# Banded attention with a routed feed-forward: the maxima products of a step go ahead of its scores on TensorE

## The chip, the cores and the metric

The kernel runs on one core of a Trainium2 chip. The metric is the device time in microseconds of that core; the kernel before has a median of 239.28 us over 3 runs. Five engines work side by side, each through its own list of instructions in order: TensorE (PE in the profile, with PEld for its weight loads), VectorE (DVE), ScalarE (ACT), GpSimd (POOL) and SyncE (SP). They meet only at semaphores.

## The reference

```python
xn = _layernorm(x, axis=-1)                       # x: 4 x 512 x 128
s = _L0_attn_ref(xn, Wq, Wk, Wv, Wo)
g = _silu(_L0_ffn_ref(xn, centroids, ln_g, ln_b, w1, b1, w2, b2))
x = x + s * g

# attention: 16 heads of 8, band of +-128 positions
q, k, v = (heads(Wq), heads(Wk), heads(Wv))
attn = jnp.einsum('bhqd,bhkd->bhqk', q, k) * SCALE
band = jnp.abs(idx[:, None] - idx[None, :]) <= WINDOW      # WINDOW = 128
attn = softmax(where(band, attn, -inf))
out = jnp.einsum('bhqk,bhkd->bhqd', attn, v)               # then out @ Wo.T

# feed-forward: each token goes to its nearest of 8 experts
assign = jnp.argmax(x @ centroids.T, axis=1)
alpha = sigmoid(affinity of the chosen expert)
h = relu(_layernorm(xs, ln_g[e], ln_b[e]) @ w1[e].T + b1[e])
ye = xs + h @ w2[e].T + b2[e]
out = alpha * ye + (1.0 - alpha) * xs
```

## The kernel before

The attention is cut into 16 units (batch times four groups of heads; four heads of a unit are worked on side by side), and each unit into 4 steps, one for each tile of 128 keys. That makes 64 steps `t` (`STEPS`). With `u, kt = divmod(t, 4)`, the first and the last step of a unit (kt 0 and 3) have scores 256 queries wide, the two in the middle (kt 1 and 2) 384, because of the band. The feed-forward of all tokens is one block ahead of step 32 (`FFN_AT`).

TensorE does in a step:

- four **scores** (`score(t, j)`, L564), one for each head j, into a ring of three banks. Score n waits until the exponential of score n-3 is done (`exp_done`). A 97th row of the operands brings in the negated maximum of each query, so the first score of a unit waits for that row (`m_placed`), which a DMA writes.
- three, in some steps four, **maxima products** (`maxima_item(n)`, L541), of a unit that comes later: q times k once more, for VectorE to reduce to a maximum for each query (`maxima`, L814). They have a ring of three banks of their own (`s_max`). Each unit has 12 of them: the first two and the last two are pairs of small matmuls, 2 x 192 or 2 x 256 wide, the other eight one matmul 320 wide. The first of a unit also waits for its q and k (`q_placed`, `k_placed`).
- at most one **task**, ahead of the fourth score (ahead of the second in step 2): a projection, a transpose, or `max_t` (L593), which turns the maxima of a unit around.
- the **outputs** (`weighted(t - 2)`, L580): four matmuls with the masked exponentials of the step two before.

ScalarE takes the exponential of each score (`exponentials`, L1145), and copies between them: `copy_pv` (L1154) in the third step of every second unit, ahead of that step's exponentials; the copy of `max_t` (L1166), and its DMA (`place_m`, L1194) behind the first exponential. VectorE reduces the maxima products. GpSimd masks two tiles of each step (L1343, L1349). The order of all of this is written out by hand in loops over t and j; there is no scheduler. Four maxima products stand in steps 0 to 3, 17, 19, 21 and 23, three in the other steps below 56, none from step 56 on. Steps 8, 10, 12, 14, 15, 20, 29, 30, 31, 39, 42, 45, 46, 47, 49, 50, 54 and 55 have three and no task.

Of the kernel before, what the change touches and what calls it, by code (L numbers as in the profile page):

```python
# [42 lines left out]
def build(nc, x, w_attn, small, w_ffn, b2, ident_in, out):  # L43
# [50 lines left out]
    def q_tiles(kt):  # L94
        return max(0, kt - 1), min(QT, kt + 2)
# [4 lines left out]
    def item_of(n):  # L100
        u, i = divmod(n, ITEMS)
        if i < 2:
            return u, i, (0, 1)
        if i >= ITEMS - 2:
            return u, NB - ITEMS + i, (0, 1)
        return u, 2 + (i - 2) // 2, ((i - 2) % 2,)

    def item_keys(block):
        return max(0, QB * block - P), min(S, QB * (block + 1) + P)

    def first_item(t):
        return FIRST + PER_STEP * t + min(t, 4) + min(max(0, (t - FFN_AT // 2) // 2), AHEAD - FIRST - 4)
# [34 lines left out]
    TURN_BANK = (4, 5, 7, 6, 7, 6)  # L147
    UNROLLED = 10
    assert TURNS == 6 and len({t for t, _, _ in tasks if t >= 0}) == len(tasks) - 1
    number = {(kind, arg): m for m, (_, kind, arg) in enumerate(tasks)}  # L150
    END = STEPS + LAG

# [3 lines left out]
    def tasks_at(t):  # L156
        return [(kind, arg) for at, kind, arg in tasks if at == t]

    with ExitStack() as ctx:
# [199 lines left out]
        def st_bank(n):  # L359
            return ST + n % RINGS if n < ST_MORE else ST + n % (2 * RINGS)  # L360
# [7 lines left out]
        def k_placed_in(b):  # L368
            return k_placed[b % 2], 16 * 3 * ((b + 1) // 2)

        def q_placed_in(pair):
            r = pair % (QRING // 2)
            return q_placed[r], 16 * 12 * (pair // (QRING // 2) + (r > 0))
# [109 lines left out]
        def _(pe):  # L483
# [35 lines left out]
            def maxima_item(n):  # L519
                u, block, head_pairs = item_of(n)  # L520
                b, g, r = u // G, u % G, u % QRING
                lo, hi = item_keys(block)
                w = hi - lo
                if n % ITEMS == 0:
                    if u == 0:
                        pe.wait_ge(qd_done[0], 2)
                        pe.wait_ge(qd0_dve, 2)
                    elif u < DIRECT:
                        pe.wait_ge(qd_done[u], 4)
                    else:  # L530
                        pe.wait_ge(*q_placed_in(u // 2))
                    if b == 0:
                        pe.wait_ge(kd_done, u + 1)
                    else:
                        pe.wait_ge(*k_placed_in(b))
                if n == first_item(FFN_AT) + 1:
                    pe.wait_ge(y_copied, NS)
                if n >= RINGS:
                    pe.wait_ge(s_max, n - RINGS + 1)
                for i, h2 in enumerate(head_pairs):  # L540
                    mm = nc.tensor.matmul(ps[:, SM + n % RINGS, w * i:w * (i + 1)],  # L541
                                          qst[0:96, r, block, 2 * h2:2 * h2 + 2, :],
                                          kst[0:96, b % 2, g, lo:hi], start=True, stop=True)
                mm.then_inc(s_full, 1)

            def score(t, j):
                u, kt = divmod(t, QT)
                b, g = u // G, u % G
                n = 4 * t + j
                lo, hi = q_tiles(kt)  # L550
                if n == ST_MORE:
                    pe.wait_ge(s_max, ITEMS * UNITS)
                if kt == 0 and j == 0:
                    pe.wait_ge(m_placed[u % QRING], 16 * (u // QRING + 1))
                    if u % G == 0 and b < 2:
                        pe.wait_ge(kst_ones, b + 1)
                if n < 2:
                    pe.wait_ge(kd_done, 3 + n)
                if n == 2:
                    pe.wait_ge(lo_done, 1)  # L560
                if n >= RINGS:
                    ahead = RINGS if n < ST_MORE + 2 * RINGS else 2 * RINGS
                    pe.wait_ge(exp_done, n - ahead + 1)
                nc.tensor.matmul(ps[:, st_bank(n), 0:P * (hi - lo)], kst[0:97, b % 2, g, P * kt:P * (kt + 1)],  # L564
                                 qst[0:97, u % QRING, P // QB * lo:P // QB * hi, j, :], start=True, stop=True).then_inc(st_full, 1)

            def weighted(t):
                u, kt = divmod(t, QT)
                b, g = u // G, u % G
                lo, hi = q_tiles(kt)  # L570
                pe.wait_ge(p_masked, t + 1)
                if t == 0:
                    pe.wait_ge(v_done, 1)
                    pe.wait_ge(xnT_done, B)
                elif kt == 0 and g == 0:
                    pe.wait_ge(misc_empty, emptied("values", b))
                if kt == 0 and g % 2 == 0 and u >= 2:
                    pe.wait_ge(pv_copied, u // 2)
                for j in range(4):
                    mm = nc.tensor.matmul(ps[32 * j:32 * j + 32, PV, P * lo:P * hi],  # L580
                                          lhs_v(b, kt, g, j), probs[:, t % RING, j, 0:P * (hi - lo)],
                                          start=(kt == 0 and g % 2 == 0),
                                          stop=(kt == QT - 1 and g % 2 == 1), skip_group_check=True)
                mm.then_inc(pv_done, 1)
# [74 lines left out]
            def feed_forward():  # L659
                pe.wait_ge(exp_done, 4 * FFN_AT)  # L660
                pe.wait_ge(s_max, first_item(FFN_AT))
                pe.wait_ge(zs_in, 16)
                turn_z(0)
                turn_z(1)
                for t in range(FFN_AT - LAG, FFN_AT):
                    weighted(t)
                hidden(0, 0)
                pe.wait_ge(misc_empty, sum(at < FFN_AT for at, _, _ in tasks))
                turn_z(2)
                pe.wait_ge(*scaled(7))  # L670
                for j in range(UNROLLED):
                    hidden(j + 1, (j + 1) % 2)
                    output(j, j % 2)
                    if j == 0:
                        pe.wait_ge(pv_copied, FFN_AT // QT // 2)
                        turn_z(3)
                    if j == 5:
                        pe.wait_ge(*scaled(11))
                        turn_z(4)
                    if j == 6:  # L680
                        pe.wait_ge(*scaled(15))
                        turn_z(5)
                pe.wait_ge(*scaled(19))
                pe.wait_ge(*scaled(NS - 1))
                with pe.Fori(UNROLLED // 2, NS // 2) as i:
                    hidden(2 * i + 1, 1)
                    output(2 * i, 0)
                    hidden(2 * i + 2, 0)
                    output(2 * i + 1, 1)
                score(FFN_AT, 0)  # L690
                maxima_item(first_item(FFN_AT))
                output(NS - 1, (NS - 1) % 2)
# [43 lines left out]
            for t in range(END):  # L736
                if t == FFN_AT:
                    feed_forward()
                more = t < MAX_STEPS


                for j in range(4):
                    if j == (1 if t == SECOND_ROW_AT else 3):
                        for kind, arg in tasks_at(t):
                            task(kind, arg)
                    if t < STEPS and (t, j) != (FFN_AT, 0):
                        score(t, j)
                        if more and first_item(t) + j < first_item(t + 1):
                            maxima_item(first_item(t) + j)
                if LAG <= t < STEPS + LAG and not FFN_AT <= t < FFN_AT + LAG:  # L750
                    weighted(t - LAG)

# [746 lines left out]
```

## Time and profile before

| | |
|---|---|
| median of 3 runs | 239.28 us (239.12 to 239.51) |
| the profiled execution | 238.06 us, of which the span from the first to the last instruction is 236.3 us |
| granted TensorE clock | 0.996 of 2.4 GHz |
| TensorE matmuls busy | 218.7 us (93%), 1743 instructions |
| TensorE weight loads busy | 156.9 us (66%) |
| VectorE busy | 166.4 us (70%) |
| ScalarE busy | 172.2 us (73%) |
| GpSimd busy | 139.0 us (59%) |

Matmuls are pipelined: the duration of one in the profile reaches past the start of the next, so the distance from start to start is what one costs TensorE. A "busy" TensorE may still be one that moves less than it could.

### The profile page before, as it was taken

To read this page: it belongs to the slowest core of one execution; us is meant where nothing else is said; L and a number is where in the kernel's file an instruction comes from. 1 tells how busy PE (TensorE), PEld (TensorE's weight loads), DVE (VectorE), ACT (ScalarE), POOL (GpSimd) and SP (SyncE) were. 2 spreads that over 40 slices of the span, in tenths; PEclk is the share of its full clock that TensorE was granted. 3 is DMA by queue.
4 is the path that set the end of the run, shared out by engine and by line. 5 is a ranking of instruction groups with operands and counts; after the bars stand their busy time and mean duration, and the time that the engine had idled before them with its cause. 6 is when DMAs were issued, how large, how long until landed. Compare 5 with 4: busy or idle time off the path is not lost.

```text
span 236.3 us, 5380 instructions
## 1 busy us (share of the span) xinstructions
PE 218.7 (93%) x1743; PEld 156.9 (66%) x1743; DVE 166.4 (70%) x424; ACT 172.2 (73%) x438; POOL 139.0 (59%) x186
## 2 busy tenths in 40 slices
PE   7689998898999799999999999998999999999973
PEld 7335774565666466776899999985677666675522
DVE  7887876798868987476777766765865776763403
ACT  8656477698777558777877877777787787788851
POOL 6699059543498889345055545565545957884550
PEclk9999999999999999999999999999999999999998
DMA  6999500861323936670011100106932110104101
GB/s 199 309 210 222 144 19 3 124 69 45 98 65 76 131 91 224 181 144 16 0 36 36 36 33 33 44 33 188 165 76 56 28 46 4 44 6 134 46 0 47
DMA packets 31513, 20.44 MB, mean 86 GB/s; under 512 B 13072, under 2 KB 28560, under 8 KB 31488
## 3 DMA queue, kind: packets, MB, share of 16 engines
q1 hardware_dynamic: 29728, 17.43, 32.5%
q0 software_dynamic: 1248, 2.57, 3.6%
q8 instruction: 13, 0.21, 0.4%
q10 hardware_dynamic: 512, 0.13, 0.3%
q14 instruction: 12, 0.10, 0.2%
HBM read 9.74 MB, written 5.13 MB: 63 GB/s over the span
## 4 chain that ended last, share of the span: by engine, by line
PE 69%; DVE 8%; ACT 6%; POOL 4%; DMA 4%; issue 4%; SPq 3%; ACTq 0%; DVEq 0%; POOLq 0%
PE ps L564 15%; PE ps L580 14%; PE ps L541 11%; PE ps L650 9%; PE ps L638 9%; SPq L417 3%; ACT probs L1145 3%; DMA qst<-mT 3%; PE ps L499 2%; PE ps L716 1%; PE ps L503 1%; POOL rstd L1376 1%; PE ps L617 1%; PE ps L656 1%; PE ps L515 1%
## 5 line engine op out<-in xcount | busy, mean ns | idle before, releaser
L1145 ACT ACTIVATE probs<-ps 128x256 f32<-128x256 f32 (+1 forms) x256 | 98.4, 445 | 36.0 <-PE ps L564 33.9
L814 DVE TENSOR_REDUCE mneg<-ps 128x1 f32<-128x320 f32 (+1 forms) x192 | 91.3, 528 | 29.3 <-PE ps L541 28.4
L564 PE MATMUL ps<-qst,kst 97*128 97x256 f32 (+1 forms) x256 | 87.7, 361 | 1.5 <-DMA qst<-mT 0.7
L564 PEld LDWEIGHTS ps<-qst,kst 97*128 97x128 f32 x256 | 47.2, 189 | 36.6 <-ACT probs L1145 20.6
L541 PE MATMUL ps<-kst,qst 96*128 96x320 f32 (+2 forms) x256 | 63.5, 299 | 1.8 <-DVE qst L996 0.8
L1343 POOL TENSOR_SCALAR_AFFINE_SELECT probs<-probs 128x512 f32<-128x512 f32 x48 | 31.3, 652 | 37.0 <-ACT probs L1145 36.4
L541 PEld LDWEIGHTS ps<-kst,qst 96*128 96x128 f32 x256 | 44.7, 190 | 6.7 <-DVE mneg L814 2.3
L580 PE MATMUL ps<-probs,vp 128*32 128x256 f32 (+1 forms) x512 | 47.3, 444 | 0.7 <-POOL probs L1349 0.5
L1349 POOL TENSOR_SCALAR_AFFINE_SELECT probs<-probs 128x512 f32<-128x512 f32 x48 | 31.2, 650 | 18.1 <-ACT probs L1145 18.1
L1354 POOL DMA_INDIRECT f_dram<-ysb,dest x23 | 22.5, 977 | 25.4 <-DVE ysb L925 25.4
L638 PE MATMUL ps<-zT,pool_ws 128*128 (+1 forms) x184 | 24.5, 276 | 0.3 <-ACT khl L1200 0.3
L638 PEld LDWEIGHTS ps<-zT,pool_ws 128*128 128x128 f32 x184 | 22.4, 192 | 0.9 <-issue 0.5
L915 DVE TENSOR_SCALAR khl<-ps,pool_ws 128x128 f32<-128x128 f32 x46 | 14.0, 346 | 8.1 <-PE ps L638 7.5
L580 PEld LDWEIGHTS ps<-probs,vp 128*32 128x32 f32 x512 | 10.3, 108 | 13.4 <-issue 7.8
L1435 POOL DMA_INDIRECT z_dram<-zrow,slot x16 | 15.9, 995 | 3.5 <-issue 3.5
L1200 ACT ACTIVATE khl<-ps,pool_ws 128x128 f32<-128x128 f32 x46 | 14.3, 363 | 1.4 <-issue 0.5
L1208 ACT ACTIVATE qhl<-wall 128x640 f32 x12 | 8.8, 737 | 5.6 <-DVE ysb L925 4.3
L650 PE MATMUL ps<-qhl,khl 128*128 128x128 f32 x96 | 12.8, 276 | 0.0
L1208 ACT ACTIVATE gtmp<-wall 128x640 f32 x12 | 8.8, 737 | 5.0 <-DVE ysb L925 5.0
L910 DVE COPY pool_ws<-wall 128x516 f32 x25 | 10.6, 425 | 1.9 <-PE ps L656 1.0
L650 PE MATMUL ps<-gtmp,khl 128*128 128x128 f32 x88 | 11.7, 276 | 0.1
L650 PEld LDWEIGHTS ps<-qhl,khl 128*128 128x128 f32 x96 | 11.7, 192 | 0.1
(144 smaller groups left out, 244.9 us busy)
## 6 DMA issues: line engine op xcount, KB each, us to landing
wall<-in_w_ffn_dram SPq DMA_DIRECT2D x8, 514.0 KB, 7.7
qst<-qhl SPq DMA_DIRECT2D x84, 32.0 KB
kst<-khl SPq DMA_DIRECT2D x9, 256.0 KB, 5.7
xn<-in_x_dram SPq DMA_DIRECT2D x8, 256.0 KB, 2.8
z_dram<-pool_ws SPq DMA_DIRECT2D x1, 1483.5 KB, 17.1
pool_ws<-z_dram SPq DMA_DIRECT2D x1, 1483.5 KB, 7.6
zrow<-f_dram SPq DMA_DIRECT2D x4, 256.0 KB, 3.5
wall<-in_b_dram SPq DMA_DIRECT2D x1, 512.0 KB, 3.7
```

The costliest lines, as they stand in the source:

```text
L541: mm = nc.tensor.matmul(ps[:, SM + n % RINGS, w * i:w * (i + 1)], qst[0:96, r, block, 2 * h2:2 * h2 + 2, :], kst[0:96, b % 2, g, lo:hi], s ...
L564: nc.tensor.matmul(ps[:, st_bank(n), 0:P * (hi - lo)], kst[0:97, b % 2, g, P * kt:P * (kt + 1)], qst[0:97, u % QRING, P // QB * lo:P // QB ...
L580: mm = nc.tensor.matmul(ps[32 * j:32 * j + 32, PV, P * lo:P * hi], lhs_v(b, kt, g, j), probs[:, t % RING, j, 0:P * (hi - lo)], start=(kt = ...
L638: mm = nc.tensor.matmul(ps[:, 2 * par + c // 2, P * (c % 2):P * (c % 2) + P], stage1[par][:, P * c:P * (c + 1)], zT[:, bass.ds(j * P, P)], ...
L650: mm = nc.tensor.matmul(ps[:, 4 + par, 0:P], hid[par][:, P * c:P * (c + 1)], stage2[par][:, P * c:P * (c + 1)], start=(c == 0), stop=(c == ...
L814: nc.vector.tensor_reduce(dst, src, AX.X, ALU.max, negate=True).then_inc(s_max, 1)
L1145: nc.scalar.activation(probs[:, t % RING, j, 0:P * (hi - lo)], ps[:, st_bank(n), 0:P * (hi - lo)], ACT.Exp, scale=SCALE).then_inc(exp_done, 1)
L1208: nc.scalar.activation(stage2[par], wall_flat[:, bass.ds(e * WW + O_W2, ST2)], ACT.Copy).then_inc(w2_staged, 1)
L1343: last = nc.gpsimd.affine_select(out=v, in_=v, compare_op=ALU.is_ge, fill=0.0, base=0, pattern=[[0, 4], [1, P]], channel_multiplier=-1)
L1349: nc.gpsimd.affine_select(out=v, in_=v, compare_op=ALU.is_ge, fill=0.0, base=0, pattern=[[0, 4], [-1, P]], channel_multiplier=1).then_inc( ...
L1354: nc.gpsimd.indirect_dma_start(out=f_dram, out_offset=bass.IndirectOffsetOnAxis(ap=dest[:, j:j + 1].bitcast(U32), axis=0), in_=ysb[:, j % ...
L1435: nc.gpsimd.indirect_dma_start(out=z_dram, out_offset=bass.IndirectOffsetOnAxis(ap=slot[:, c:c + 1].bitcast(U32), axis=0), in_=zrow[:, c, ...
```

## The change

In each step's loop over j the maxima product now stands ahead of the score with the same j. With M for a maxima product, S for a score, T for the task and W for the outputs, a step of three products was S0 M0 S1 M1 S2 M2 T S3 W and is M0 S0 M1 S1 M2 S2 T S3 W. A step of four was S0 M0 S1 M1 S2 M2 T S3 M3 W and is M0 S0 M1 S1 M2 S2 T M3 S3 W. Nothing is added or removed, and the orders of the other engines are the same.

```diff
@@ -744,9 +744,9 @@
                         for kind, arg in tasks_at(t):
                             task(kind, arg)
                     if t < STEPS and (t, j) != (FFN_AT, 0):
-                        score(t, j)
                         if more and first_item(t) + j < first_item(t + 1):
                             maxima_item(first_item(t) + j)
+                        score(t, j)
                 if LAG <= t < STEPS + LAG and not FFN_AT <= t < FFN_AT + LAG:
                     weighted(t - LAG)
```

TensorE's order in step 29, a step of three products without a task (L541 is a maxima product, L564 a score, L580 the outputs), before:

```order
L564 MATMUL ps<-qst,kst 128x384 [waits exp_done]
L541 MATMUL ps<-kst,qst 128x320 [waits s_max]
L564 MATMUL ps<-qst,kst 128x384 [waits exp_done]
L541 MATMUL ps<-kst,qst 128x320 [waits s_max]
L564 MATMUL ps<-qst,kst 128x384 [waits exp_done]
L541 MATMUL ps<-kst,qst 128x320 [waits s_max]
L564 MATMUL ps<-qst,kst 128x384 [waits exp_done]
L580 MATMUL ps<-probs,vp 32x256 [waits p_masked]
L580 MATMUL ps<-probs,vp 32x256 x3
```

and now:

```order
L541 MATMUL ps<-kst,qst 128x320 [waits s_max]
L564 MATMUL ps<-qst,kst 128x384 [waits exp_done]
L541 MATMUL ps<-kst,qst 128x320 [waits s_max]
L564 MATMUL ps<-qst,kst 128x384 [waits exp_done]
L541 MATMUL ps<-kst,qst 128x320 [waits s_max]
L564 MATMUL ps<-qst,kst 128x384 [waits exp_done] x2
L580 MATMUL ps<-probs,vp 32x256 [waits p_masked]
L580 MATMUL ps<-probs,vp 32x256 x3
```

Three scores with a product behind each and a fourth alone have become three products with a score behind each; the fourth score follows the third at once (the row with x2), and the outputs follow them as before.

TensorE's order in step 9, where unit 4's first product waits for its q and k (k placed by SyncE's DMAs, `q_placed1` the q; L593 is the task `max_t`), before:

```order
L564 MATMUL ps<-qst,kst 128x384 [waits exp_done]
L541 MATMUL ps<-kst,qst 128x192 [waits s_max]
L541 MATMUL ps<-kst,qst 128x192
L564 MATMUL ps<-qst,kst 128x384 [waits exp_done]
L541 MATMUL ps<-kst,qst 128x192 [waits s_max,kd_done,q_placed1]
L541 MATMUL ps<-kst,qst 128x192
L564 MATMUL ps<-qst,kst 128x384 [waits exp_done]
L541 MATMUL ps<-kst,qst 128x256 [waits s_max]
L541 MATMUL ps<-kst,qst 128x256
L593 MATMUL ps<-ident,mneg 16x128 [waits s_max,misc_empty]
L564 MATMUL ps<-qst,kst 128x384 [waits exp_done]
L580 MATMUL ps<-probs,vp 32x256 [waits p_masked]
```

and now:

```order
L541 MATMUL ps<-kst,qst 128x192 [waits s_max]
L541 MATMUL ps<-kst,qst 128x192
L564 MATMUL ps<-qst,kst 128x384 [waits exp_done]
L541 MATMUL ps<-kst,qst 128x192 [waits s_max,kd_done,q_placed1]
L541 MATMUL ps<-kst,qst 128x192
L564 MATMUL ps<-qst,kst 128x384 [waits exp_done]
L541 MATMUL ps<-kst,qst 128x256 [waits s_max]
L541 MATMUL ps<-kst,qst 128x256
L564 MATMUL ps<-qst,kst 128x384 [waits exp_done]
L593 MATMUL ps<-ident,mneg 16x128 [waits s_max,misc_empty]
L564 MATMUL ps<-qst,kst 128x384 [waits exp_done]
L580 MATMUL ps<-probs,vp 32x256 [waits p_masked]
```

The second score of the step, which stood ahead of the product that waits for `q_placed1`, now stands behind it.

TensorE's order in step 32, right behind the last matmuls of the feed-forward (L650), where the product waits until VectorE has taken the last feed-forward tile out of its bank (`y_copied`), before:

```order
L650 MATMUL ps<-qhl,khl 128x128 x3
L564 MATMUL ps<-qst,kst 128x256 [waits exp_done]
L541 MATMUL ps<-kst,qst 128x256 [waits s_max,y_copied]
L541 MATMUL ps<-kst,qst 128x256
L564 MATMUL ps<-qst,kst 128x256 [waits exp_done]
L541 MATMUL ps<-kst,qst 128x320 [waits s_max]
L593 MATMUL ps<-ident,mneg 16x128 [waits s_max,misc_empty]
L564 MATMUL ps<-qst,kst 128x256 [waits exp_done]
```

and now:

```order
L650 MATMUL ps<-qhl,khl 128x128 x3
L541 MATMUL ps<-kst,qst 128x256 [waits s_max,y_copied]
L541 MATMUL ps<-kst,qst 128x256
L564 MATMUL ps<-qst,kst 128x256 [waits exp_done]
L541 MATMUL ps<-kst,qst 128x320 [waits s_max]
L564 MATMUL ps<-qst,kst 128x256 [waits exp_done]
L593 MATMUL ps<-ident,mneg 16x128 [waits s_max,misc_empty]
L564 MATMUL ps<-qst,kst 128x256 [waits exp_done]
```

Here too the score that stood ahead of the waiting product stands behind it.

## Rows read from the trace of the kernel before

**Rows 1.** The page: busy time of each engine, and shares of the chain that ended last.

```profile
PE 218.7 (93%) x1743; PEld 156.9 (66%) x1743; DVE 166.4 (70%) x424; ACT 172.2 (73%) x438; POOL 139.0 (59%) x186
...
PE 69%; DVE 8%; ACT 6%; POOL 4%; DMA 4%; issue 4%; SPq 3%; ACTq 0%; DVEq 0%; POOLq 0%
```

**Rows 2.** Waits of the whole span: engine, line, who released it: us, times, longest.

```profile
PEld ps L564 <- ACT probs L1145: 20.6, 43, 0.8
```

**Rows 3.** Timeline, step 29: start us, us, engine, line, op, idle before.

```profile
105.03 0.45 PE L564 MATMUL ps<-qst,kst 97*128 97x384 f32 x1
...
105.31 0.31 PE L541 MATMUL ps<-kst,qst 96*128 96x320 f32 x1
...
105.46 0.34 PE L564 MATMUL ps<-qst,kst 97*128 97x384 f32 x1
...
105.51 0.49 ACT L1145 ACTIVATE probs<-ps 128x384 f32<-128x384 f32 x1 [0.63 <-PE ps L564]
...
106.05 0.19 PEld L564 LDWEIGHTS ps<-qst,kst 97*128 97x128 f32 x1
...
106.42 0.64 PE L580 MATMUL ps<-probs,vp 128*32 128x256 f32 x8
...
106.99 0.19 PEld L564 LDWEIGHTS ps<-qst,kst 97*128 97x128 f32 x1 [0.41 <-ACT probs L1145]
```

**Rows 4.** Timeline, step 12 (scores 256 wide), ScalarE and TensorE.

```profile
62.09 0.38 PE L564 MATMUL ps<-qst,kst 97*128 97x256 f32 x1
...
62.51 1.28 ACT L1145 ACTIVATE probs<-ps 128x256 f32<-128x256 f32 x4 [0.71 <-PE ps L564]
...
62.97 0.19 PEld L564 LDWEIGHTS ps<-qst,kst 97*128 97x128 f32 x1
...
63.29 0.85 PE L580 MATMUL ps<-probs,vp 128*32 128x384 f32 x8
```

**Rows 5.** Timeline, the fourth score of step 50, behind ScalarE's copy L1154.

```profile
200.93 0.19 PEld L564 LDWEIGHTS ps<-qst,kst 97*128 97x128 f32 x1 [0.36 <-ACT probs L1145]
```

**Rows 6.** Timeline, step 36, the task max_t, the fourth score's load and the outputs.

```profile
169.00 0.27 PE L593 MATMUL ps<-ident,mneg 128*16 128x128 f32 x1
...
169.31 0.16 PEld L580 LDWEIGHTS ps<-probs,vp 128*32 128x32 f32 x8
```

**Rows 7.** The chain that ended last, steps 0 to 3: start us, us, what.

```profile
31.22 0.33 PE ps L564
...
31.58 0.39 ACT probs L1145
...
36.34 2.94 POOL rstd L1376
```

**Rows 8.** Timeline, step 9: TensorE at the wait for q, and ScalarE.

```profile
54.51 0.36 PE L564 MATMUL ps<-qst,kst 97*128 97x384 f32 x1
...
55.45 0.47 PE L541 MATMUL ps<-kst,qst 96*128 96x192 f32 x2 [0.58 <-DMA qst<-qhl]
...
56.16 1.01 ACT L1145 ACTIVATE probs<-ps 128x384 f32<-128x384 f32 x2 [0.76 <-PE ps L564]
...
56.19 0.27 PE L593 MATMUL ps<-ident,mneg 128*16 128x128 f32 x1
```

**Rows 9.** Timeline, the end of step 21 on TensorE.

```profile
86.95 0.42 PE L541 MATMUL ps<-kst,qst 96*128 96x320 f32 x1 [0.15 <-DVE mneg L814]
...
87.30 0.64 PE L580 MATMUL ps<-probs,vp 128*32 128x256 f32 x8
```

**Rows 10.** Timeline, step 32 behind the feed-forward, TensorE and ScalarE.

```profile
157.64 0.36 PE L564 MATMUL ps<-qst,kst 97*128 97x256 f32 x1
...
158.27 0.50 PE L541 MATMUL ps<-kst,qst 96*128 96x256 f32 x2 [0.26 <-DVE ysb L925]
...
158.93 0.77 ACT L1145 ACTIVATE probs<-ps 128x256 f32<-128x256 f32 x2 [0.50 <-PE ps L564]
```

**Rows 11.** Timeline, the first score of step 20 at the wait for its row of maxima.

```profile
83.04 0.39 PE L564 MATMUL ps<-qst,kst 97*128 97x256 f32 x1 [0.69 <-DMA qst<-mT]
```

## Prediction

> **What bounds the kernel now.** I read the page first. TensorE is busy 93% of the span, and PE makes up 69% of the chain that ended last, with no other engine over 8% [rows 1]. So the question is not which engine has too much work, but whether TensorE's own path from one block of outputs to the next gets longer or shorter. The change gives TensorE no instruction more or less, so it can act only through waits: who stands behind a wait that is not over, and who stands ahead of it.
>
> The list of waits comes next. TensorE's weight loads of the scores wait 20.6 us for the exponentials, 43 times [rows 2]. Most of that is waiting under outputs that are still running: in step 29 the load of the next step's first score is put down to an exponential, yet it starts where the outputs end, 0.57 us after they began (106.42 to 106.99) [rows 3]. The timeline of one step shows which wait is real. Step 29 has its first score S0 at 105.03, its exponential at 105.51, lasting 0.49, so to 106.00. The load of the fourth score S3 starts at 106.05, 0.05 behind that end, and the outputs W at 106.42, 0.37 behind the load. From S0 to W are 1.39 us [rows 3]. S3 reuses the bank of S0, so it must wait for S0's exponential. The loop S0, exponential, S3, W ends at the very time at which TensorE would get there by its own work: the slack is nil. Whatever moves S0 back inside its step moves W back.
>
> **The steps of three products without a task.** The order becomes M0 S0 M1 S1 M2 S2 S3 W. S0 now stands behind M0. A product 320 wide costs TensorE 0.15 us from start to start (105.31 to 105.46) [rows 3]; the load that is bared behind the outputs is paid by whoever comes first, and is the same in both orders. So S0 ends 0.15 later, its exponential ends 1.12 instead of 0.97 after the step's start, S3's load starts at 1.17 and W at 1.17 + 0.37 = 1.54, where it was 1.39. Unblocked, the same instructions would still need 1.39. The step loses 0.15 us.
>
> Ten steps with scores 384 wide are of this kind: 10, 14, 29, 30, 42, 45, 46, 49, 50, 54. In 10, 42 and 50 ScalarE copies (L1154) ahead of S0's exponential, and S3 is held by that already: its load in step 50 waits until 200.93 with 0.36 us idle [rows 5]. S0 can come 0.15 later there for nothing. Seven remain: 7 x 0.15 = 1.05 us.
>
> Eight have scores 256 wide: 8, 12, 15, 20, 31, 39, 47, 55. In step 12 S0 is at 62.09, the first of four exponentials that take 1.28 together starts at 62.51, S3's load at 62.97 and W at 63.29 [rows 4]. A quarter of 1.28 is 0.32, and by the step above the release comes 0.05 behind the end: about 62.9, so S3 has some 0.06 us of slack, its last product being a pair. It loses about 0.09. Step 15 has no pair and loses 0.15. Steps 31, 39, 47 and 55 have pairs as M1 and M2, which stretch the way from S0 to S3 by more than 0.1 us more, and lose nothing. Steps 8 and 20 lie ahead of waits for DMAs (below) that swallow it. Together 0.24 us.
>
> At this place a rule of the Trainium skill speaks. S3's load starts 0.05 behind the exponential; it waits with its matmul [rows 3]. The Trainium skill (TensorE: Matmul & The Clock Gate, Step-by-step: what each phase is for) says that the queue pulls weight loads ahead of matmuls in flight, while the matmuls keep their order. By that, the load of S3 would be hidden under S2, and with the 0.06 us from load to matmul in each of seven steps the sum would be 0.4 us smaller. The trace shows the load at the wait, so I don't take this off.
>
> **Steps with a task** keep T between S2 and S3. The shortest is `max_t`: in step 36 it starts at 169.00 together with S3's load, and W comes at 169.31 [rows 6]. There T takes 0.11 us of the distance, and M1 in these steps is a pair; that covers 0.15. All longer tasks cover it well. I take nothing; the lower bound is nothing too, the upper 0.05 in each of eight such steps, 0.4 us.
>
> **Steps of four products** have M3 between T and S3 now, so S3 waits for nothing. Nothing is lost there, except in steps 0 and 21.
>
> **Four places where something stood ahead of a wait.**
>
> - Step 0. S3 follows the task at 31.22, its exponential at 31.58 lets GpSimd start its constants, and this chain runs through the 2.94 us of L1376 at 36.34 [rows 7], then the projections and 21 DMAs of SyncE to the wait in step 9. M3 (320 wide) now stands ahead of S3: +0.15.
> - Step 9. M1 waits until 55.45 for the q of unit 4. S1 ran at 54.51, ahead of it, and ScalarE's next two exponentials, S2 and S3, started at 56.16 [rows 8]. Now S1 stands behind M1. It starts when S2 did, and ScalarE has three exponentials to take from 56.16 on. Spaced 0.4 us (a step's first at 0.49, the next overlap), S3's starts at 56.96. Before, it could start 0.48 behind T (56.19), at 56.67. +0.29, and ScalarE has copies queued behind which end the chain into step 10. TensorE by itself would lose only S1's 0.18.
> - Step 21. M3 waits for VectorE until 86.95, and W follows at 87.30 [rows 9]. VectorE is busy there without a gap, so the wait stays. S3 ran in its shadow and now follows it: M3 0.25 with its bared load, S3 0.31 to W, makes 0.56 instead of 0.35: +0.21.
> - Step 32. S1 ran at 157.64, under the wait of M1 until 158.27; the exponentials of S2 and S3 started at 158.93 and took 0.77, to 159.70 [rows 10]. Now S1 comes at 158.60, behind the pair M1; its exponential starts at about 158.92, and three of 0.3 us each end at about 159.9: +0.2, on ScalarE, which sets this stretch up to step 34.
>
> One place gains. In step 20 the first score waits at 83.04 for its row of maxima, 0.69 us [rows 11]; M0 can now run under that wait. But VectorE's busy stretch up to 86.95 sets the end of step 21, so the gain of 0.2 is swallowed. Products that come earlier also feed VectorE earlier, which costs and gains nothing where it waits for them anyway.
>
> **Sum.** 1.05 + 0.24 + 0.15 + 0.29 + 0.21 + 0.20 = 2.14 us, on the profiled execution's own 238.06 us: 240.2 us, or +0.9%. The median lies 1.22 us above that execution, so I forecast 239.28 + 2.14 = 241.4 us. Its own range is 240.7 to 242.3.
>
> **The rivals.**
>
> - Only the four places lose (0.85 us), since in the steady steps the exponential's delay is met by slack that the one step does not show, for instance a load pulled ahead. 240.1 us. Against it: the 0.05 us between exponential and load. 15%.
> - The loss is larger. S0 might be pushed back by the whole distance of a first instruction behind the outputs, 0.28 us (105.03 to 105.31), not 0.15, because its load isn't hidden under M0: 7 x 0.28, 0.45 for steps 12 and 15, 0.85 for the places, and some 0.09 in eight `max_t` steps, 4.0 us: 243.3 us. Against it: inside a step every load hides under the matmul ahead of it. 10%.
> - The change does nothing measurable: the small losses are taken up by waits on DMAs and on ScalarE later. 239.3 us. 11%.
> - Faster. VectorE gets each step's first product one score earlier, about 0.28 us. If the tasks and products that wait for maxima, and the row of maxima in step 20, lie on the path more than the chain shows, the 0.69 us at 83.04 [rows 11] and the 0.15 us at 86.95 [rows 9] come back, and nothing steady is lost: 238.5 us. It decides if VectorE is late more often than the exponentials are. Against it: VectorE's busy stretch at step 20 starts with work that doesn't come from these products. 8%.
>
> **How the numbers follow.** The forecast has 56%. A measurement of this kernel can tell about 0.2%, that is 0.5 us, from no change. Slower by more than that: 56 + 15 + 10 = 81%; within it: 11%; faster: 8%. The range for 8 in 10 leaves out the faster case, part of no change and the tail above: 239.3 to 242.8 us.
>
> **What would show it.** In the changed trace, a step like 29 must have 1.54 us from its first product to W, with S3's load 0.05 behind the end of the first exponential and about 0.15 us of idle or stretched S3; steps with a `max_t` task must be as long as before; the fourth score of step 50 must be held as before. In step 9, M1 must wait until about 55.6 and three exponentials follow it; in step 32, TensorE must stand idle from about 157.6 to 158.27. If the steady steps are as long as before, the first rival holds. If W comes earlier than 1.39 us anywhere, my account of S3's wait is wrong.

## The result, and the profile after the change

The changed kernel takes 240.85 us (median of 20 runs, 239.66 to 245.0); the kernel before, in the same comparison, takes 239.48 us (20 runs, 238.31 to 244.65). The ratio is 1.0058, with a 95% interval of 1.0040 to 1.0077: the change costs 1.4 us (0.96 to 1.84). I had forecast a loss of 2.14 us and a time of 241.4 us, with 240.7 to 242.3 as the forecast's own range; the time came in near its lower end. Some runs of both kernels fell into a slower state (that of 245.0 us at a granted clock of 0.976), and this ratio and all the others leave such runs out. The direction and most of the places came as forecast. The sum was too large by some 0.7 us: one term was mostly not there, and parts of others were taken back further on. One place was missed.

The page of the changed kernel, profiled execution of 241.15 us: busy times and chain [rows 1]:

```profile
PE 220.4 (92%) x1743; PEld 156.8 (66%) x1743; DVE 165.6 (69%) x424; ACT 171.6 (72%) x438; POOL 139.1 (58%) x186
...
PE 61%; DVE 11%; ACT 7%; SPq 7%; DMA 5%; POOL 4%; issue 4%; ACTq 0%; DVEq 0%; POOLq 0%
```

The work is the same, instruction for instruction. The busy PE grew by 1.7 us all the same, because a short wait between two matmuls counts as busy here: each of the seven steps that lose 0.15 us below shows 0.14 or 0.15 us more of busy PE, and in step 29 the fourth score begins, at 108.04, before the modelled end of the third. In the chain SyncE's queue went from 3% to 7% and DMA from 4% to 5%: that is step 40, the place I missed.

The list of waits (engine, line, releaser: us, times, longest) answers to [rows 2]:

```profile
PEld ps L541 <- DVE mneg L814: 19.4, 36, 0.8
...
PEld ps L564 <- ACT probs L1145: 7.4, 21, 0.8
```

The 20.6 us put down to the exponentials became 7.4, and the waits under VectorE's maxima grew from 2.3 to 19.4 us. Neither is a gain or a loss: most of it is waiting under outputs that still run, and the product's load is now what stands there.

A step without a task, step 29, answers to [rows 3] (start us, us, engine, line, op, idle before):

```profile
106.87 0.42 PE L541 MATMUL ps<-kst,qst 96*128 96x320 f32 x1
...
107.50 0.49 ACT L1145 ACTIVATE probs<-ps 128x384 f32<-128x384 f32 x1 [0.74 <-PE ps L564]
...
108.04 0.19 PEld L564 LDWEIGHTS ps<-qst,kst 97*128 97x128 f32 x1 [0.22 <-ACT probs L1145]
...
108.42 0.64 PE L580 MATMUL ps<-probs,vp 128*32 128x256 f32 x8
```

From the first product to the outputs are 1.55 us, where they were 1.39 and 1.54 were forecast. The exponential ends at 107.99 and the load of S3 starts 0.05 behind it, after 0.22 us of idle time. The outputs follow 0.38 behind the load.

### The profile page after: what moved, and what is told of

Read it like the earlier page. It is cut to its first block, busy times and chain, and to the rows that moved or that the text cites. A ratio compares the mean times of both kernels' runs of the same rounds, so it can differ in the third digit from the quotient of the medians.

```text
span 239.4 us, 5380 instructions
## 1 busy us (share of the span) xinstructions
PE 220.4 (92%) x1743; PEld 156.8 (66%) x1743; DVE 165.6 (69%) x424; ACT 171.6 (72%) x438; POOL 139.1 (58%) x186
## 4 chain that ended last, share of the span: by engine, by line
PE 61%; DVE 11%; ACT 7%; SPq 7%; DMA 5%; POOL 4%; issue 4%; ACTq 0%; DVEq 0%; POOLq 0%
PE ps L541 12%; PE ps L580 11%; PE ps L564 11%; PE ps L638 8%; PE ps L650 8%; SPq L417 7%; ACT probs L1145 3%; DVE mneg L814 3%; DMA qst<-qhl 2%; DMA qst<-mT 2%; PE ps L499 2%; PE ps L503 1%; DMA xn<-in_x_dram 1%; POOL rstd L1376 1%; PE ps L656 1%
## 5 line engine op out<-in xcount | busy, mean ns | idle before, releaser
L564 PE MATMUL ps<-qst,kst 97*128 97x256 f32 (+1 forms) x256 | 79.8, 341 | 2.1 <-DMA qst<-mT 1.2
L541 PE MATMUL ps<-kst,qst 96*128 96x320 f32 (+2 forms) x256 | 69.7, 323 | 2.7 <-DMA qst<-qhl 1.2
L541 PEld LDWEIGHTS ps<-kst,qst 96*128 96x128 f32 x256 | 44.0, 189 | 34.8 <-DVE mneg L814 19.4
L564 PEld LDWEIGHTS ps<-qst,kst 97*128 97x128 f32 x256 | 47.3, 189 | 11.6 <-ACT probs L1145 7.4
L580 PE MATMUL ps<-probs,vp 128*32 128x256 f32 (+1 forms) x512 | 47.3, 444 | 0.7 <-POOL probs L1349 0.5
L580 PEld LDWEIGHTS ps<-probs,vp 128*32 128x32 f32 x512 | 10.3, 108 | 13.5 <-issue 8.1
L650 PE MATMUL ps<-qhl,khl 128*128 128x128 f32 x96 | 12.8, 276 | 0.0
L650 PEld LDWEIGHTS ps<-qhl,khl 128*128 128x128 f32 x96 | 11.7, 192 | 0.1
L650 PE MATMUL ps<-gtmp,khl 128*128 128x128 f32 x88 | 11.6, 275 | 0.0
```

The lines of the kernel that those rows point to most:

```text
L650: mm = nc.tensor.matmul(ps[:, 4 + par, 0:P], hid[par][:, P * c:P * (c + 1)], stage2[par][:, P * c:P * (c + 1)], start=(c == 0), stop=(c == ...
```

## Where the time went, step by step

I compared the kernels by the start of the outputs (L580) of each step. The offset is that start in one kernel less the same start in the kernel before (from its profiled execution). Where the offset grows, time is lost. A column holds the growth over its steps, both ends included, and the last one the offset at the last outputs. All numbers are us.

| kernel | up to step 4 | 5 to 10 | 11 to 18 | 19 to 28 | 29 to 31 | feed-forward to 34 | 35 to 41 | 42 to 53 | 54 to end | end |
|---|---|---|---|---|---|---|---|---|---|---|
| changed | +1.27 | +.26 | +.36 | -.05 | +.33 | -.32 | +.60 | +.55 | +.08 | 3.08 |
| e1_steady_back | +.14 | +.29 | -.03 | +.23 | 0 | -.07 | -.06 | +.06 | +.04 | .60 |
| e2_places_back | +1.20 | +.01 | +.38 | -.21 | +.32 | -.26 | -.03 | +.51 | +.08 | 2.00 |
| e3_first_pair | +.60 | +.01 | +.35 | -.25 | +.33 | -.47 | -.01 | +.48 | +.11 | 1.15 |
| e4_other_pairs | +1.41 | +.27 | +.01 | +.61 | -.01 | +.01 | -.01 | +.04 | 0 | 2.33 |
| e5_half_exp_after | +2.30 | +.12 | 0 | +.47 | -.03 | +.02 | +.24 | -.16 | -.11 | 2.85 |
| e6_half_exp_before | +1.65 | -.14 | -.07 | +.16 | -.07 | -.40 | -.06 | -.41 | -.03 | .63 |
| e7_only_14_32_40 | +1.47 | -.01 | +.16 | +.52 | -.01 | +.34 | +.32 | -.01 | +.01 | 2.79 |
| e8_only_21_29_34 | +1.71 | +.01 | +.03 | +.25 | +.15 | -.39 | -.01 | 0 | 0 | 1.75 |
| e9_copy_later | +.03 | -.29 | +.08 | -.02 | 0 | -.21 | 0 | -.31 | -.07 | -.79 |

Two columns would mislead whoever had only one pair of traces. The first is the opening. In the changed kernel the first score waited for its row of maxima:

```profile
30.44 0.39 PE L564 MATMUL ps<-qst,kst 97*128 97x256 f32 x1 [0.68 <-DMA qst<-mT]
```

In the kernel before it started at 29.16 without a wait. That isn't the change. The kernels e6, e7 and e8 have the order of before there, and they waited too: 0.20, 1.22 and 1.45 us, with the first score at 30.82, 30.62 and 30.87.

Over the ten other traces the column runs from +0.03 to +2.30, with no relation to the order. Seven of them waited for this row, which took 3.8 to 5.1 us in their chains; e4 came late without that wait, from further ahead. The second is the feed-forward. The profiled execution of before has a 0.28 us gap of TensorE at 125.1, ahead of the row `125.36 1.13 PE L650`. None of the other ten traces has it there, and e6 and e9 have before's order in the steps around it. So 0.28 us of the feed-forward's column belong to that one execution of before. With it taken out, e4 and e5 grew by 0.3 us there and e7 by 0.6. Of this, 0.18 to 0.25 is steps 32 and 33 (below). Most of the rest of e7's is one longer wait inside the feed-forward: TensorE stood idle for 0.74 us until 136.95, where before has 0.33 until 134.73. The orders of before (e6, e8, e9) still differ by up to 0.2 us in this column.

## Experiments

All comparisons of time are with runs of the kernel before on the same chip: a median of 238.99 us for the first four, 238.99 again for e9, and one run of 240.14 for e5 to e8.

**e1: the steps of three products without a task put back.**

```diff
+ product_first = t not in (8, 10, 12, 14, 15, 20, 29, 30, 31, 39, 42, 45, 46, 47, 49, 50, 54, 55)
+ if not product_first:
+     score(t, j)
  if more and first_item(t) + j < first_item(t + 1):
      maxima_item(first_item(t) + j)
- score(t, j)
+ if product_first:
+     score(t, j)
```

> The changed kernel, with the score ahead of the product again in the 18 steps of three products and no task (8, 10, 12, 14, 15, 20, 29, 30, 31, 39, 42, 45, 46, 47, 49, 50, 54, 55). Theory (the ring first score - exponential - fourth score - outputs has no slack in these steps, and the places 0, 9, 21, 32 and 40 lose apart from it): step 29 is back at 1.39 us from its first instruction to the outputs, and the offset against the kernel before grows by nothing at 12, 14, 15, 29, 30, 45, 46, 49 and 54, but still at 9, 21, 32 and 40. The steady steps gave the changed kernel about 1.3 us in its profile, so by time about 0.5 us (0.2 to 0.9) above the kernel before. Rival A (TensorE loses wherever two scores stand next to each other, as ps banks or the exponentials bunch): these steps are a third of all, so only a third of the loss goes, and about 1.0 us above before is left. Rival B (the loss is in the opening and the waits for DMAs alone): it stays at 1.4 us.

Measured: 238.76 us, ratio 1.0018 (0.9994 to 1.0041), so +0.4 us (-0.1 to +1.0). In the trace the offset grows by nothing at 12, 14, 15, 29, 30, 45, 46, 49 and 54. It still grows by 0.14 in the opening, by 0.30 over steps 9 and 10, by 0.20 over 20 and 21, and by 0.17 from the product that waits in step 32 to the projection in step 33. All of that the theory had, but step 40 didn't lose (below). Rival B falls by time (1.4 us, outside the interval) and rival A's 1.0 us lies at its edge.

**e2: steps 0, 9, 21, 32 and 40 put back**, by the same edit with `t not in (0, 9, 21, 32, 40)`.

> The changed kernel, with the score ahead of the product again in steps 0, 9, 21, 32 and 40 alone. Theory: the steady steps keep their 0.15 us each (12, 14, 15, 29, 30, 45, 46, 49, 54, some 1.3 us together), the offset no longer grows at 9, 21, 32 and 40, and the opening is 0.14 us shorter unless a DMA is late: by time about 1.1 us (0.8 to 1.4) above the kernel before. Rival B (the opening and the waits for DMAs alone cost): about 0 to 0.3 us above before. Rival A (two scores next to each other): about 1.3 us, as 51 of 56 steps are unchanged, but then with growth spread over all steps.

Measured: 240.42 us, ratio 1.0072 (1.0046 to 1.0098), so +1.7 us (1.1 to 2.3), more than expected; of rival B's 0 to 0.3 nothing is left. The trace has 0.12, 0.15 and 0.15 in steps 12, 14 and 15, and 0.15 in 29 and 30. Steps 45, 46, 49 and 54 have 0.14 or 0.15. Nothing is lost in steps 9 and 40. With before's gap at 125 us taken out, the trace grows by 1.1 us behind the opening, at the lower edge of the interval by time. Part of the difference is in the opening. Its first score came 1.00 us late, at 30.16, and step 4 came 1.20 late, although step 0 has the order of before. The 0.20 comes from step 1, where the fourth product now stands ahead of the fourth score; GpSimd's mask, at 34.22 in the kernel before, waits for that score's exponential:

```profile
35.39 0.64 POOL L1347 TENSOR_SCALAR_AFFINE_SELECT probs<-probs 128x512 f32<-128x512 f32 x1 [0.18 <-ACT probs L1149]
```

So putting step 0 back bought nothing here. The rest of the difference is not shown.

**e3: the product first in the first pair alone**, with `product_first = j == 0`.

> Product ahead of the score in the first pair of each step alone: M0 S0 S1 M1 S2 M2 T S3 M3. The third and fourth score are no longer together. Theory: the first score is still 0.15 us later, so the steady steps lose their 0.15 us each as in the changed kernel; S1 of steps 9 and 32 is back ahead of the wait, M3 of steps 0 and 21 back behind S3, and of the places only step 40 (its first product waits for q) still costs. About 1.2 us (0.8 to 1.6) above the kernel before. Rival A (two scores together ahead of the outputs are what costs): the steady steps are back at 1.39 us, about 0 to 0.3 us above.

Measured: 239.78 us, ratio 1.0048 (1.0017 to 1.0078), so +1.15 us, as the theory said (1.2). Here no two scores stand together ahead of the outputs, but the first score is still behind M0, and steps 14, 15, 29, 30, 45, 46, 49 and 54 lose 0.13 to 0.16 us each as before. So it isn't the two scores that cost. Step 40, which I had expected to lose here, lost nothing.

**e4: the product first in all pairs but the first**, with `product_first = j > 0`.

> Product ahead of the score in all pairs but the first: S0 M0 M1 S1 M2 S2 T M3 S3. Third and fourth score stay together ahead of the outputs in the steps of three products. Theory: the first score is where it was, so the steady steps are at 1.39 us again; steps 0, 9, 21 and 32 still lose, step 40 doesn't. About 0.5 us (0.1 to 0.9) above the kernel before. Rival A: the steady steps lose as in the changed kernel, about 1.2 us above.

Measured: 240.39 us, ratio 1.0061 (1.0034 to 1.0088), so +1.5 us, where 0.5 (0.1 to 0.9) was expected: a miss by time, and the number is rival A's. The trace says that rival A is wrong all the same, as no step of three products without a task loses anything (29 to 31: -0.01; 42 to the end: +0.04). Step 29, with the two scores together, from first score to outputs:

```profile
107.32 0.44 PE L564 MATMUL ps<-qst,kst 97*128 97x384 f32 x1
...
108.72 0.64 PE L580 MATMUL ps<-probs,vp 128*32 128x256 f32 x8
```

That is 1.40 us. The loss is in other places: 0.26 over steps 9 and 10, 0.60 over 19 to 28, of which 0.14 is step 23. In step 21 M3 waits for VectorE with S3 behind it, 0.77 us here against 0.15 in [rows 9]:

```profile
88.94 0.41 PE L541 MATMUL ps<-kst,qst 96*128 96x320 f32 x1 [0.77 <-DVE mneg L818]
```

I had priced this place at 0.2 us. Why VectorE was later in this order I haven't settled.

**e5 and e6: the first exponential of the 18 steps takes half its columns**, in the changed order and in that of before. This takes about a third of the time off one suspect and leaves every instruction where it is; the other half of those tiles is not computed.

```diff
+ w = P * (hi - lo)
+ if j == 0 and t in (8, 10, 12, 14, 15, 20, 29, 30, 31, 39, 42, 45, 46, 47, 49, 50, 54, 55):
+     w = w // 2
- nc.scalar.activation(probs[:, t % RING, j, 0:P * (hi - lo)], ps[:, st_bank(n), 0:P * (hi - lo)],
+ nc.scalar.activation(probs[:, t % RING, j, 0:w], ps[:, st_bank(n), 0:w],
```

> The changed kernel; the exponential of the first score of the 18 steps of three products and no task takes half its columns (the other half of that tile isn't computed), so it lasts some 0.2 us less. All orders are those of the changed kernel. Theory (the ring first score - exponential - fourth score is what holds the outputs): the delay of 0.15 is more than paid back, steps 14, 29, 30, 45, 46, 49 and 54 have 1.39 us or slightly less from first product to outputs, and the offset against the kernel before doesn't grow there. Rival (the two scores together, or the bared load of the first product, cost the 0.15): the steps stay at 1.54 us. Nothing else changes: 0.14 in step 0, some 0.27 in steps 9 and 10, 0.17 behind the feed-forward.

> The kernel before with the same halved exponential (half of that tile isn't computed). Theory: TensorE's own work sets 1.39 us there, the ring only touches it, so step 29 is shorter by 0.05 us at most. Rival (the ring holds the kernel before too, so the change only adds to a wait that was there): 0.1 to 0.2 us shorter in each such step. Its opening and its feed-forward are those of the kernel before: if TensorE's stall of 0.28 us at 125.1 belongs to the kernel before, it is there again; if it was one execution's, it is not. The same holds for the first score's wait for its row of maxima at 29 to 30 us, which the profile of before did not have and those of three other orders had, 0.3 to 0.7 us.

Measured, one run each: 240.91 us and 239.18 us beside 240.14 of before. The steps decide. Step 29 of e5, in the changed order:

```profile
107.92 0.42 PE L541 MATMUL ps<-kst,qst 96*128 96x320 f32 x1
...
108.55 0.33 ACT L1148 ACTIVATE probs<-ps 128x192 f32<-128x192 f32 x1 [0.74 <-PE ps L564]
...
109.30 0.64 PE L580 MATMUL ps<-probs,vp 128*32 128x256 f32 x8
```

With an exponential of 0.33 instead of 0.49 us, M0 to outputs is 1.38 us instead of 1.55, and nothing is lost at 14, 29, 30, 45, 46, 49 and 54 (the growth is -0.02 to 0; in step 15 it is +0.04). The order is that of the changed kernel. So the 0.15 us is the exponential's, not that of the bared load or of the two scores. The same step of e6, in the order of before:

```profile
106.63 0.45 PE L564 MATMUL ps<-qst,kst 97*128 97x384 f32 x1
...
107.98 0.64 PE L580 MATMUL ps<-probs,vp 128*32 128x256 f32 x8
```

That is 1.35 us: the ring of first score, exponential and fourth score holds the kernel before too, but by 0.04 us only. "The slack is nil" [rows 3] was right, and a little less than nil. In steps 10, 42 and 50 e6 gained more, 0.16, 0.16 and 0.13: there the exponential stands behind the copy L1154 [rows 5], and e9 builds on that. e6 had no gap at 125 us, and it did wait for its first row (0.20 us of idle time, first score at 30.82). Behind the last outputs its span grew by another 0.37 us.

**e7 and e8: the product first in steps 14, 32 and 40 alone, and in 21, 29 and 34 alone**; the edit is e1's, with `t in (14, 32, 40)` and `t in (21, 29, 34)`.

> The kernel before with the product ahead of the score in steps 14, 32 and 40 alone. Theory: the offset grows by 0.15 in step 14 and by nothing in step 40, where M0 waits for q but the wait is hidden unless a DMA is late (0.6 us of waiting without loss in two orders so far). Step 32: my prediction said 0.20 for it; an order with step 32 put back still lost 0.18 up to the task at 163 us, so I now expect 0 to 0.05 there. Rival: 0.2 in step 32, and 0.24 or more in step 40.

> The kernel before with the product ahead of the score in steps 21, 29 and 34 alone. Theory: 0.2 in step 21, 0.15 in step 29, and 0.15 to 0.18 in step 34, as the first score's exponential there stands ahead of ScalarE's copy of the key projection (L1140 here), for which VectorE and then TensorE's next projection wait: idle before that projection 0.84 instead of 0.69. Rival: nothing in step 34, since the loss behind the feed-forward comes from step 32. If step 21 loses 0.2 although steps 12 to 15 haven't, VectorE's stretch gives back only what came before it.

Measured, one run each: 240.85 and 239.81 us beside 240.14. A single changed step costs the same as in the whole change: +0.15 in step 14 and +0.14 in step 29. Step 34 loses nothing. TensorE idles longer ahead of its projection, 0.84 instead of 0.69 us, but only because its own work there was done earlier: from the projection in step 33 to that in step 34 are 3.06 us in both. My theory of step 34 falls.

Step 32 does lose. From M1 to the projection in step 33 were 1.94 us before (158.27 to 160.21), and e7 has 2.19 (160.49 to 162.68). In the changed kernel it is 2.12:

```profile
159.94 0.51 PE L541 MATMUL ps<-kst,qst 96*128 96x256 f32 x2 [0.38 <-DVE ysb L925]
...
160.60 0.94 ACT L1145 ACTIVATE probs<-ps 128x256 f32<-128x256 f32 x3 [1.00 <-PE ps L564]
...
162.06 1.02 PE L499 MATMUL ps<-xnT,wqk 128*128 128x512 f32 x2
```

Three exponentials instead of two follow the wait [rows 10] and end at 161.54, 1.60 behind M1 instead of 1.43. The loss is 0.17 to 0.25 us, and the forecast had 0.20. e2, with step 32 put back and step 33 not, also has 2.11, so step 33's own order costs as much when step 32's doesn't. The two don't add up. I had wrongly expected 0 to 0.05 in e7, because I read e2 as a sign that step 32 was free.

Step 40 loses 0.32 in e7, 0.35 in e5, 0.65 in the changed kernel, and nothing in e1 and e3, all with the product first. What differs is how long SyncE took to issue the twelve q transfers ahead of it. SyncE's queue and TensorE's first product in the changed kernel:

```profile
168.31 9.82 SPq L417 DMA_DIRECT2D qst<-qhl  x12
...
179.88 0.47 PE L541 MATMUL ps<-kst,qst 96*128 96x192 f32 x2 [0.57 <-DMA qst<-qhl]
```

In the kernel before, where the first score stands ahead of that product:

```profile
166.45 8.78 SPq L417 DMA_DIRECT2D qst<-qhl  x12
...
177.64 0.37 PE L541 MATMUL ps<-kst,qst 96*128 96x192 f32 x2
```

And in e1, whose twelve issues also took 8.78 us, from 167.01 to 175.79:

```profile
177.94 0.47 PE L541 MATMUL ps<-kst,qst 96*128 96x192 f32 x2
```

Twelve issues in 8.78 us: nothing lost. In 9.46 (e5): 0.35. In 9.51 (e7): 0.32. In 9.82: 0.65. With the score first, e4 took 9.30 us and e2 9.16, and neither lost anything. Wherever they took more than 8.78, the whole excess is one issue, of 0.86 to 1.73 us instead of 0.69. What makes it longer is open; it was longer in orders of both kinds.

How much of this is the change's? In the three traces that waited, M0 started 1.75 to 1.77 us behind the twelfth issue. By my estimate from that, q arrived at about 177.0 in the kernel before, 0.65 us ahead of M0, and at 177.55 in e1, 0.4 ahead. So the margin was 0.65 us and the change took 0.22 of it, the time of the one score. From a late M0 to the outputs are 1.40 us in the changed kernel and were 1.18 before (177.64 to 178.82), so where q is late for both orders the change costs those 0.22 us and the rest is that execution's own. No run with the score first had issues slow enough to show it.

**e9: a try at a kernel better than both.** If the exponential of the first score is what holds these steps, ScalarE's copy should not stand ahead of it.

```diff
- if j == 0 and kt == 2 and u % 2 == 0 and 2 <= u < UNITS and u != FFN_AT // QT:
-     copy_pv(u // 2 - 1)
+ copies = j == 0 and kt == 2 and u % 2 == 0 and 2 <= u < UNITS and u != FFN_AT // QT
+ if copies and t not in (10, 42, 50):
+     copy_pv(u // 2 - 1)
  if t < STEPS:
      exponentials(t, j)
+ if copies and t in (10, 42, 50):
+     copy_pv(u // 2 - 1)
```

(and in step 55 the product ahead of the score)

> A try at a kernel better than both. The kernel before, with two edits: ScalarE's copy L1154 of the finished outputs comes behind the first score's exponential instead of ahead of it in steps 10, 42 and 50, and in step 55 alone the product stands ahead of the score. Theory (the ring first score - exponential - fourth score - outputs sets these steps, and the copy stands in it): the half-width exponential gave 0.16, 0.16 and 0.12 us in steps 10, 42 and 50; the copy out of the way should give the same, and step 56 the 0.10 us that the changed kernel gained there: 0.5 us less than before, 0.998. Rival: the outputs of that step wait for the copy (they begin a new pair in the same bank), which then ends some 0.1 us later than now, so nothing or less is gained: 0 to +0.3 us.

Measured: 237.76 us against 238.99, ratio 0.9963 (0.9935 to 0.9991): 0.9 us faster than before (0.2 to 1.6), and so the fastest order here. Step 50, which was held by the exponential until 200.93 in [rows 5]:

```profile
198.98 0.44 PE L564 MATMUL ps<-qst,kst 97*128 97x384 f32 x1
...
199.85 0.59 ACT L1157 ACTIVATE oT<-ps 128x512 f32<-128x512 f32 x1
...
200.55 0.19 PEld L580 LDWEIGHTS ps<-probs,vp 128*32 128x32 f32 x8 [0.36 <-issue]
...
200.58 0.64 PE L580 MATMUL ps<-probs,vp 128*32 128x256 f32 x8
```

The fourth score now starts without a wait, at 200.07, and the copy sits behind the first exponential. The trace has -0.22 over steps 10 and 11, -0.21 over 42 and 43, -0.09 in 50 and -0.10 in 56, with +0.03 in 55: 0.6 us, about the 0.5 expected and within the interval of the timed 0.9. The outputs of step 50 did not reach the 1.39 us of step 29: they came 1.60 behind the first score, 1.69 before. The rival had named what stops them. In these three steps the outputs begin a new pair in the bank that the copy empties, and they wait for it (`pv_copied`): their loads start 0.11 or 0.12 us behind the copy's end in all three (200.44 to 200.55 here). So the copy still holds these steps, by about 0.2 us each (0.55 to 0.58 us from the fourth score's load to the outputs, where step 29 has 0.37); the rival was right in this and wrong in that it left nothing to gain.

## Why the prediction was right in direction and too large in size

Of the rivals, "only the four places lose" falls with step 29 (1.55 us, not 1.39), "the loss is larger" with the same step (0.15 lost, not 0.28), and "nothing" and "faster" with the time. The forecast's own terms:

- **The steps of three products without a task, 384 wide: 7 x 0.15.** The mechanism was right and is shown: e3 and e4 tell it from the two scores together, e5 and e6 from everything but the exponential. All seven (14, 29, 30, 45, 46, 49, 54) lost 0.14 or 0.15 in the changed kernel. Steps 10, 42 and 50 lost nothing of their own, as forecast. The rule of the Trainium skill (TensorE: Matmul & The Clock Gate, Step-by-step: what each phase is for), that weight loads are pulled ahead of matmuls in flight, would have made this 0.4 us smaller; the load at 108.04, 0.05 behind the exponential's end, shows that this load, whose matmul waits, was not pulled ahead of that wait.
- **The steps 256 wide: 0.24.** Step 12 lost 0.11 (forecast 0.09) and step 15 0.15 (0.15). But step 13 gave 0.07 of step 12's back. Steps 31, 39, 47 and 55, forecast at nothing, lost 0 to 0.04, and step 56 gained 0.10 after step 55, as its first score no longer waited. I hadn't foreseen that gain.
- **What was given back.** Here the sum failed. I added up the steps as if each loss reached the end. Steps 12 to 15 lost 0.3 ahead of a stretch that VectorE and a DMA set, steps 19 to 21 [rows 9, 11]. There the three kernels that came with that loss grew by -0.05, -0.21 and -0.25, while the others grew by -0.01 to +0.61. So some 0.2 us or more of it vanished. The prediction called that same stretch the limit when it counted step 20's gain as swallowed, and did not apply it to the losses ahead of it.
- **Step 0: 0.15.** e1 shows 0.14 where the row of maxima is on time. In the changed kernel the row was late by 1.28 us, from 29.16 to 30.44, and the offset at step 4 is 1.27: M0 ran under the wait, and that paid for M3. e3, with M0 first but M3 behind S3, shows the two apart: late by 0.76 (29.16 to 29.92), offset 0.60. As the row was late in seven of eleven traces, this term is mostly nil. Nor is it step 0's alone: e2, with step 0 back, lost 0.20 by step 1.
- **Step 9: 0.29.** Steps 9 and 10 lost 0.30 in e1; in the changed kernel steps 8 to 10 lost 0.28 together. M1 waited until 56.73 (55.45 plus the offset), and three exponentials from 57.43 on took the place of two. As forecast.
- **Step 21: 0.21.** M3 waited until 88.64 with S3 behind it, and the outputs came 0.52 behind M3 instead of 0.35. In size it is only roughly confirmed: orders with M3 first grew by 0.2 to 0.6 there when nothing was given back, orders with S3 first by -0.01 to 0.52. This stretch varies by as much as the term.
- **Step 32: 0.20.** 0.17 to 0.25, as forecast, on ScalarE; but step 33's order alone costs as much, and I had put nothing on it.
- **Steps with `max_t`, and of four products: nothing.** The offset is flat through 22 to 28 and 35 to 38, by 0.03 at most.
- **Step 40: missed.** I listed four places where something stood ahead of a wait and looked for waits in the trace of before. Step 40 had none there: by the estimate above, q landed 0.65 us ahead of its product. The step lost 0 to 0.65 us, by SyncE's pace, of which the change's own part is 0.22 us at most.

By steps, with the opening taken out, the changed kernel has +.28 (8 to 10), +.34 (11 to 15), -.03 (16 to 28), +.33 (29 to 31), -.12 in the last outputs ahead of the feed-forward (e2 and e5 have the same), +.17 (32, 33) and +.63 (42 to the end): 1.6 us without step 40. The timed 1.4 us (0.96 to 1.84) holds that. Of the 0.75 by which the forecast stood above the timed value, some 0.2 is what was given back by step 21, 0.15 step 0, and 0.3 the gains in steps 13, ahead of the feed-forward and in 56, none of which I had. Step 40 works the other way, by up to 0.22 us in an execution whose q is late, so this account is no closer than the interval.

## What to carry to other kernels

Find the ring that touches TensorE's own path with no slack, here first score, exponential, and the fourth score that reuses its bank: whatever moves its first member back is lost in full, even work that is on the path anyway and costs nothing in itself. Then ask of each loss what wait comes next and who sets it, because a loss ahead of a stretch that another engine sets is given back there; and look for waits that aren't in the trace because work ahead of them covers them by a few tenths of a microsecond, part of it the very instruction that is moved. And once the ring is known, look what else stands in it: moving ScalarE's copy in three steps gained 0.5 us by the trace, where the reordering only lost.

## What the runs showed that I had not expected

- The same opening, in kernels of identical order there (e6, e7, e8 and e9 beside before), had reached step 4 at +0.03 to +1.71 us; the late ones waited for one 8 KB row of maxima, beside busy DMA engines. This is more than the whole effect of the change, and nearly as large as the spread of the compared runs of before on the chip of the first four experiments (237.65 to 239.64).
- Twelve equal DMA issues on SyncE took 8.78 us in five of the eleven traces and up to 9.82 in the others, each time by one issue, of up to 1.73 us.
